# Five dense blocks in a turn of 17, with windows of six nodes, in the first sweep of a graph network

**Profile.** One profiled execution on the slowest core, in us unless ns is written; L12 is line 12 of the kernel. 1 busy time (PEld: TensorE's weight loads), 2 busy tenths in 40 slices (PEclk: granted clock), 3 DMA queues, 4 the chain that ended last, 5 costly groups with the idle time before them and its releaser, 6 DMA issues. The chain is left out here.

```text
span 4058.1 us, 63400 instructions
## 1 busy us (share of the span) xinstructions
PE 3160.5 (78%) x14944; PEld 2100.0 (52%) x14944; DVE 1872.0 (46%) x5768; ACT 771.0 (19%) x2103; POOL 2857.7 (70%) x2879
## 2 busy tenths in 40 slices
PE   6787877878788787855777778777787777777778
PEld 5454545555455554533555555555555555555457
DVE  7444444444444444465444444444444444444443
ACT  4211121211211112125111111111111111111110
POOL 2677777777777777715777777777777777777772
PEclk8899989989899998975888887888878888888889
DMA  5433333333333333335333333333333333333335
GB/s 179 123 100 100 98 100 99 99 100 99 100 99 99 101 98 100 99 124 164 106 106 107 107 107 107 107 107 107 106 107 107 107 107 107 107 106 108 106 107 159
DMA packets 237630, 443.58 MB, mean 109 GB/s; under 512 B 90540, under 2 KB 141808, under 8 KB 237468
## 3 DMA queue, kind: packets, MB, share of 16 engines
q0 software_dynamic: 135552, 370.33, 31.7%
q1 hardware_dynamic: 95408, 66.46, 5.7%
q10 hardware_dynamic: 6636, 6.40, 0.5%
HBM read 410.33 MB, written 32.64 MB: 109 GB/s over the span
## 5 line engine op out<-in xcount | busy, mean ns | idle before, releaser
L1104 POOL DMA_INDIRECT rows<-h_tab,idx x1612 | 1607.4, 997 | 496.7 <-issue 439.4
L722 POOL DMA_INDIRECT rows<-g_tab,idx x1212 | 1182.3, 975 | 430.0 <-issue 361.5
L1135 PE MATMUL bank<-rows,work 128*128 128x256 f32 x3232 | 1088.6, 496 | 447.4 <-DMA rows<-h_tab,idx 444.0
L1135 PEld LDWEIGHTS bank<-rows,work 128*128 128x128 f32 x3232 | 767.8, 249 | 654.6 <-issue 522.8
L1200 DVE TENSOR_TENSOR scratch<-scratch,fc 128x256 f32<-128x256 f32 x406 | 173.3, 427 | 893.7 <-ACT scratch L1161 893.1
L743 PE MATMUL bank<-big,work 128*128 128x256 f32 x2450 | 582.2, 387 | 0.0
L743 PEld LDWEIGHTS bank<-big,work 128*128 128x128 f32 x2450 | 449.0, 190 | 57.4
L733 PE MATMUL bank<-big 128*128 128x392 f32 x800 | 370.3, 598 | 129.2 <-DVE big L908 120.6
L1171 ACT ACTIVATE work<-bank 128x64 f32<-128x64 f32 x404 | 90.5, 224 | 1607.2 <-PE bank L1135 1607.2
L1115 PE MATMUL bank<-scratch 40*128 40x256 f32 x812 | 323.5, 482 | 7.8 <-PEq L1406 7.3
L1192 DVE TENSOR_TENSOR work<-work,scratch 128x512 f32<-128x512 f32 x405 | 281.0, 694 | 72.7 <-DVE work L1186 72.7
(11 more groups left out here) (175 smaller groups left out, 2324.2 us busy)
## 6 DMA issues: line engine op xcount, KB each, us to landing
rows<-h_tab,idx POOLq DMA_INDIRECT x1612, 2.8
rows<-g_tab,idx POOLq DMA_INDIRECT x1212
scratch<-in_emb_rows SPq DMA_DIRECT2D x101, 80.0 KB
xh_tab<-rows SPq DMA_DIRECT2D x25, 256.0 KB, 2.2
g_tab<-big SPq DMA_DIRECT2D x25, 256.0 KB, 2.4
big<-xh_tab SPq DMA_DIRECT2D x5, 1280.0 KB, 14.2
x_tab<-rows SPq DMA_DIRECT2D x25, 256.0 KB, 2.1
h_tab<-rows SPq DMA_DIRECT2D x25, 256.0 KB, 2.2
```

Source lines behind the costliest of these rows:

```text
L722: pool.indirect_dma_start(out=m.rows[:, a, j, :], out_offset=None, in_=m.g_tab, in_offset=bass.IndirectOffsetOnAxis(ap=m.idx[:, q, J * a + ...
L1104: pool.indirect_dma_start(out=m.rows[:, a, j, :], out_offset=None, in_=m.h2_tab, in_offset=bass.IndirectOffsetOnAxis(ap=m.idx[:, q, J * a ...
L1135: last = nc.tensor.matmul(sums[b], m.sel[:, b, j, :, :].rearrange("p c n -> p (c n)"), m.rows[:, a, j, :], start=(j == 0), stop=(j == J - 1))
```

**Starting point.**

- measured, median of three: 4059.59 us
- the profiled execution: its time, its span: 4060.0 us, 4058.1 us
- sweep one, about 126 to 1730 us: 1604 us
- busy in that stretch: PE, GpSimd, VectorE, ScalarE: 1295.70, 1181.96, 679.46, 273.46 us
- clock granted to TensorE in that stretch: 0.92 of full speed
- sweep two, about 1950 to 4000 us: PE, GpSimd busy: 1599.29, 1557.99 us

**Task.**

```
deg = jnp.maximum(segment_sum(ones, dst, 6250), 1.0);  deg_isqrt = deg ** (-0.5)
h = relu(layernorm(x))
# layer 0: msgs = edge_weight[:, None] * h[src]; agg = segment_sum(msgs, dst)
#          y = relu(batchnorm(agg @ w1.T)) @ w2.T * deg_isqrt;  h0 = relu(batchnorm(y)) + h
x = x + h0
h = relu(layernorm(x))
# layer 1: out = (products of h[src] with edge_attr_4 and four 64x64 matrices)
#          * (silu(edge_attr_10 @ fc_w1 / sqrt(10)) @ fc_w2 ...);  summed over dst, / 4
x = x + layer1
```

**Patch.** Sweep one gets turns of its own: 17 slots with 12 gathered and 5 dense blocks, 23 of them, and a last turn of 12 gathered blocks. A dense chunk's window has 6 nodes in place of 8. Where a slot has products, the transposition of its pair is issued in the next slot behind that slot's products. The masks are made five blocks ahead, apart from the weights (two ahead), and the columns for the look-ups are copied in the turn before. Sweep two keeps its turns and has its own number of rounds.

```diff
-DENSE = 4
-GATHERED = MACRO - DENSE
-REAL_SB = -(-E // SB_EDGES)
 SB = -(-REAL_SB // SLOTS) * SLOTS
 TURNS = SB // MACRO
 LAST_SB = SB - TURNS * MACRO
-assert LAST_SB == SLOTS and TURNS * MACRO * SB_EDGES <= E
+assert LAST_SB == SLOTS
 GROUPS = SB // SLOTS
-RUNS = TURNS * GATHERED + LAST_SB
+DENSE, GATHERED = 5, 12
+TURN1 = DENSE + GATHERED
+TURNS1 = REAL_SB // TURN1
+DENSE_SB = TURNS1 * DENSE
+assert REAL_SB == TURNS1 * TURN1 + GATHERED
+QUADS1 = GATHERED // SLOTS
+GROUPS1 = -(-TURN1 // SLOTS)
+ALL_GROUPS = TURNS1 * GROUPS1 + QUADS1
+RUNS = (TURNS1 + 1) * GATHERED
 CHUNKS = DENSE * J
-ALL_CHUNKS = TURNS * CHUNKS
-WD = 8
+ALL_CHUNKS = TURNS1 * CHUNKS
+WD = 6
+DENSE_SCALE = 5.334
+AHEAD = 5
+MASKS = 6
...
-                    link(nc.vector.scalar_tensor_tensor(m.spanmax[:, :], m.spanmax8[:, :], float(W // WD), m.spanmax[:, :],
+                    link(nc.vector.scalar_tensor_tensor(m.spanmax[:, :], m.spanmax8[:, :], DENSE_SCALE, m.spanmax[:, :],
...
+def turns_one(eng, m, body):
+
+    turns(eng, m, body, 1, TURNS1, TURN1, GATHERED)
...
-        look_ups = {u: range(4 * u, 4 * u + 4) for u in range(4)}
+        look_ups = {u: range(5 * u, 5 * u + 5) for u in range(4)}
         products = {u: range(6 * u - 24, 6 * u - 18) for u in range(4, 11)} | {11: range(42, NTILES)}
-        additions = {u: range(2 * u - 8, 2 * u - 6) for u in range(4, 12)}
-        final_additions = {1: range(0, 6), 2: range(6, 11), 3: range(11, CHUNKS)}
-        low_bits = {5 + 2 * k: range(4 * k, 4 * k + 4) for k in range(CHUNKS // 4)}
+        additions = {u: range(5 * u // 2 - 10, 5 * (u + 1) // 2 - 10) for u in range(4, 12)}
+        low_bits = {5 + 2 * k: range(5 * k, 5 * k + 5) for k in range(CHUNKS // 5)}
         evict_dense, turn_at = 11, 13
-        assert 4 * 4 == CHUNKS and 6 * 7 < NTILES
-        round_additions = (TURNS + 1) * CHUNKS + 1
+        later_turned = [u for u in products if u % 2 == 1]
...
             def step(r, i, u):
-                q, a = u // SLOTS, u % SLOTS
-                pair = gathered(i, u) and u % 2 == 1
+                q = u // SLOTS
+                pair = u < GATHERED and u % 2 == 1
                 if u in products and not last_turn(i):
                     multiply(r, i, products[u])
+                if u - 1 in later_turned and not last_turn(i):
+                    turn_pair(r, i, u - 1)
                 if pair:
                     sum_pair(r, i, u)
                 if not last_turn(i):
                     for c in look_ups.get(u, ()):
                         look_up(r, i, c)
-                if pair:
+                if pair and (last_turn(i) or u not in later_turned):
                     turn_pair(r, i, u)
                 if u == turn_at and not last_turn(i):
                     turn_dense(r, i)
-                if a == SLOTS - 1:
-                    pe.wait_ge(deg_sel, r * GROUPS + i * QUADS + q + 2)
+                if closes_group(u):
+                    rows = W if u == TURN1 - 1 else P
+                    pe.wait_ge(deg_sel, group_of(r, i, q) + 2)
                     pe.sem_inc(mark_pe, 1)
-                    nc.tensor.matmul(deg, m.deg_hiw[:, :], m.deg_lo[:, :], start=False, stop=False).then_inc(deg_done, 1)
-                pe.wait_ge(sel_ready, sb_of(r, i, u) + 2)
+                    nc.tensor.matmul(deg, m.deg_hiw[0:rows, :], m.deg_lo[0:rows, :], start=False, stop=False).then_inc(deg_done, 1)
+                pe.wait_ge(mask_ready, sb_of(r, i, u) + 2)
                 pe.sem_inc(mark_pe, 1)
-                count_edges((u + 1) % SLOTS)
+                count_edges(0 if u == TURN1 - 1 or last_turn(i) and u == GATHERED - 1 else u + 1)
...
+            def mask(t, u, count):
+
                 rel = m.rel[:, bass.ds(t, 1), :].rearrange("p t j -> p (t j)")
-                nc.vector.tensor_tensor(m.maskb[:, slot], m.iota[:, :].unsqueeze(1).to_broadcast([P, J, W]),
+                nc.vector.tensor_tensor(m.maskb[:, u % MASKS], m.iota[:, :].unsqueeze(1).to_broadcast([P, J, W]),
                                         rel.unsqueeze(2).to_broadcast([P, J, W]), ALU.is_equal).then_inc(mask_ready, 1)
+
+            def select(t, u, count):
+
                 dve.wait_ge(mask_ready, count + 1)
-                if in_run:
-                    w = m.w_edge[:, bass.ds(wrapped * J, J)]
-                    nc.vector.tensor_tensor(m.sel0[:, slot], m.maskb[:, slot], w.unsqueeze(2).to_broadcast([P, J, W]),
-                                            ALU.mult).then_inc(sel_ready, 1)
...
             def step(r, i, u):
-                q, a = u // SLOTS, u % SLOTS
-                t, g = i * MACRO + u, sb_of(r, i, u)
-                if u == 0:
-                    groups = 1 if last_turn(i) else QUADS
-                    if not last_turn(i):
-                        for k, src in enumerate((m.code, m.w8[:, :])):
-                            nc.vector.tensor_copy(m.cols[:, k, :], src[:, bass.ds(i * CHUNKS, CHUNKS)])
-                    nc.vector.tensor_copy(m.window_at[:, 0, 0:groups], m.window_hi[:, bass.ds(i * QUADS, groups)])
-                    nc.vector.tensor_copy(m.window_at[:, 1, 0:groups], m.window_lo[:, bass.ds(i * QUADS, groups)]
-                                          ).then_inc(cols_ready, 1)
-                    dve.wait_ge(cols_ready, r * (TURNS + 1) + i + 1)
-                    dve.sem_inc(mark_d, 1)
+                q = u // SLOTS
+                g = sb_of(r, i, u)
+                if not last_turn(i):
+                    if u == 0:
+                        dve.wait_ge(cols_ready, r * (TURNS1 + 1) + i + 1)
+                    for c in look_ups.get(u, ()):
+                        look_up(r, i, c)
                 dve.wait_ge(count_ready, g + 1)
                 dve.sem_inc(mark_d, 1)
-                select(t + 2, (u + 2) % SLOTS, g + 2, gathered(i, (u + 2) % MACRO))
-                if last_turn(i):
-                    before = len(final_additions.get(1, ())) if u == 2 else 0
-                    if u == 2:
-                        add_pair(r, i, 1, before)
-                    if u in final_additions:
-                        add_dense(r, i, final_additions[u], u // 2)
-                    if a == SLOTS - 1:
-                        degrees(r, i, q)
-                        add_pair(r, i, 3, CHUNKS)
-                    return
-                for c in look_ups.get(u, ()):
-                    look_up(r, i, c)
-                if a == SLOTS - 1:
+                v, t = beyond(i, u + AHEAD)
+                mask(t, v, g + AHEAD)
+                v, t = beyond(i, u + 2)
+                if v < GATHERED:
+                    select(t - SB if last_turn(i) and t >= SB else t, v, g + 2)
+                if u == 1:
+                    groups = QUADS1 if last_turn(i) else GROUPS1
+                    nc.vector.tensor_copy(m.window_at[:, 0, 0:groups], m.window_hi[:, bass.ds(i * GROUPS1, groups)])
+                    nc.vector.tensor_copy(m.window_at[:, 1, 0:groups], m.window_lo[:, bass.ds(i * GROUPS1, groups)]
+                                          ).then_inc(window_ready, 1)
+                if closes_group(u):
+                    dve.wait_ge(window_ready, r * (TURNS1 + 1) + i + 1)
                     degrees(r, i, q)
                 if u % 2 == 0 and 2 <= u <= GATHERED:
-                    add_pair(r, i, u - 1, min(max(2 * u - 8, 0), CHUNKS))
+                    add_pair(r, i, u - 1, sum(len(c) for v, c in additions.items() if v < u))
                 if u in additions:
                     add_dense(r, i, additions[u], u // 2)
+                if last_turn(i):
+                    if u == GATHERED - 1:
+                        add_pair(r, i, u, CHUNKS)
+                    return
                 if u in low_bits:
                     dve.wait_ge(build_ready, chunk_of(r, i, CHUNKS) + 2)
                     dve.sem_inc(mark_d, 1)
                     low(i + 1, low_bits[u])
-
-            rounds = dve.value_load(m.rounds_i[0:1, 0:1], min_val=1, max_val=KROUND)
+                if u == 4:
+                    dve.wait_ge(build_ready, chunk_of(r, i, CHUNKS) + 2)
+                    dve.sem_inc(mark_d, 1)
+                    columns(i + 1)
```

More of the change, by code:

```diff
@@ L53 @@
 NEIGHBOURS = 16.0
-DST_TILES = -(-SB // P)
-TILE_TURNS = P // MACRO
+DST_TILES = -(-RUNS // P) + -(-DENSE_SB // P)
+DENSE_TILE = DST_TILES - 1
+assert DENSE_TILE * P >= RUNS and DENSE_SB <= P and DST_TILES * P >= SB
+TILE_ROWS = tuple(min(P, RUNS - P * k) for k in range(DENSE_TILE)) + (DENSE_SB,)
 f32, i32, bf16 = mybir.dt.float32, mybir.dt.int32, mybir.dt.bfloat16
@@ L320, in tables @@
                     for k in range(DST_TILES):
-                        rows = min(P, SB - P * k)
-                        sp.dma_start(m.dst_f[0:rows, k, :].bitcast(i32), dst_rows[P * k:P * k + rows, :]).then_inc(dst_in[k], 16)
+                        rows = TILE_ROWS[k]
+                        sp.dma_start(m.dst_f[0:rows, k, :].bitcast(i32), dst_rows[sum(TILE_ROWS[:k]):sum(TILE_ROWS[:k]) + rows, :]).then_inc(dst_in[k], 16)
```

(151 more changed lines are left out.)

146 lines of the change are left out of this document (79 added, 67 removed).

**Estimate beforehand.** GpSimd's gathers, about 1.27 us each, were taken to bound sweep one. Fewer gathers (76), two fewer turns with products (5) and shorter waits (14) sum to 95 us less: 3,965 us, range 3,925 to 4,005.

**After the run.** Run time went down by 3.0%.

The changed kernel takes 3935.44 us (median of four runs, 3934.14 to 3938.09) against 4059.83 us for the kernel before: 124.4 us less, a ratio of 0.9695 (0.9678 to 0.9712). All of it lies in sweep one. The first fence is the table of stretches of the changed kernel (stretch, its length; busy us and count of PE, PEld, VectorE, ScalarE and GpSimd; granted clock, DMA share, GB/s).

What follows compares the result with a forecast made beforehand.

Steps and rivals of the forecast that it cites:

- The gathers set the pace: Sweep one: GpSimd's 1,212 gathers, about 1.27 us each back to back, bound it; only 68.5 us of waits fall to TensorE.
- 60 gathers are 76 us, all on the path, and nothing on the other engines has to grow: Sweep one: 303 gathered blocks become 288, 60 x 1.27 = 76 us less, with no added work on other engines.
- Most of that is not what GpSimd waits for: Sweep one: TensorE's waits of 65.7, 38.8 and 31.6 us in fifteen turns mostly do not delay GpSimd; 15 to 30 us gained.
- by a quarter to a half: Sweep one: expected fall of GpSimd's 40.0 us of waits in fifteen turns, 15 to 30 us over the sweep.
- The sum: 95 us: Whole kernel: 76 + 5 + 14 = 95 us less, giving 3,965 us.
- the term for gathers (76): Sweep one: 60 gathers fewer at 1.27 us each, 76 us less.
- The term for waits (5 + 14): GpSimd in sweep one: some 5 us from two fewer turns with products, 14 us from round trips taken out.
- all waits of GpSimd gone: Whole kernel: the case in which GpSimd no longer waits at all, some 3,915 us.
- twice the waits: Whole kernel: the case in which GpSimd's waits double, about 4,045 us.
- A second round, near 5,470 us: Sweep one: a dense chunk spanning more than six nodes forces another round, near 5,470 us; slower given 0.10.

**Why the time came out inside the range, and the reason given was half wrong.**

**What the change does, by the runs.** The main cause is that TensorE's order of work, with its waits for VectorE and ScalarE, set the length of a turn before, and was shortened until the gathers set it; only then do 60 gathers fewer count. Neither half alone brings the 124 us. With the new composition alone (12 gathered and 5 dense blocks, windows of six nodes) the kernel took 4050 us, 10 less than before. With the transposition moved alone, in the old composition, it took 4007 us, about 55 less, and stood at the gathers' pace: 1.279 us for each of 1,212. With everything it takes 3935 us, some 70 us less again, which is about what 60 gathers at 1.28 us (77 us) bring where TensorE no longer binds.

**The gathers set the pace: wrong for the kernel before.** The prediction read it from GpSimd's record, 0.957 us for a gather and 0.30 us of its own issue to the next, and only 68.5 us of waits for TensorE. With a quarter of the gathers left out of the kernel before it took 4052.8 us, 7 less, and GpSimd waited 489.1 us. A nearly full engine was not the limit; by itself it would have been through the sweep about 3% sooner than TensorE. The sign was in the trace before: TensorE waited 2.5 us for gathered rows in the whole sweep, so it was never late for want of them, and GpSimd's waits came at the same few places of a turn, each time for TensorE's sums. For the changed kernel the statement is right: there GpSimd issues without waiting, TensorE waits 83.5 us for rows, and a quarter of the gathers less brings 72 us.

**60 gathers are 76 us, all on the path, and nothing on the other engines has to grow: right in size, wrong in its condition.** The new composition lowers the floor that the gathers set by 77 us, but it lengthens TensorE's turn from 63.4 to 66.4 us. The fifth slot without products accounts for most of that: it took 2.65 us, 1.81 of them waiting for VectorE. With TensorE's order unrelieved, 10 us are left of the 77.

**"Most of that is not what GpSimd waits for": the step that failed.** The prediction named the waits of TensorE for look-up rows, evicted pairs and edge counts, and let them count for 15 to 30 us. They were part of the order that set the turn. In the old composition the move of the transposition alone, which takes away the waits for evicted pairs, gave about 55 us. In the new one, going back on masks and look-ups (masks two blocks ahead, the columns for the look-ups copied in their own turn, the look-ups behind the masks on VectorE) costs 68 us (4003 against 3935). Going back on the transposition there costs only 19 us (3955 against 3935), although the waits it brings back come to about 62 us, as TensorE then has 58.7 us of waiting for rows in the 23 turns to take them up. GpSimd's waits fell from 68.5 to 10.4 us, not by a quarter to a half.

**The sum: 95 us against 124 us measured.** By the gathers' pace after (1.284 us) the term for gathers (76) came out at 77. The term for waits (5 + 14) came out at 47; that is the whole miss. That the time lies in the range is partly luck: the largest term was worked out as if the gathers set the pace before, and it came true only because the same change relieved TensorE by more than the prediction allowed. The prediction's own case for that, all waits of GpSimd gone, was 3,915 us, 10 us under the range; the waits did nearly all go, and the time was 3935. Two of its figures are slightly off: 700 to 1600 us holds 14 turns of look-ups, not fifteen (448 passes at 32 a turn), and twice the waits would add up to 4,052 us, not 4,045. Nothing hangs on either.

**A second round, near 5,470 us: did not occur.** 920 look-up passes, two for each of 460 chunks, are one round.

The Trainium skill, in Perfetto Trace Analysis, section Optimization Strategy, says to look for the gaps on the engine one means to speed up, to find which semaphore each waits on, and to make those dependencies start sooner. This case's trace agrees where the engine is TensorE: 295.6 us of its gaps in the sweep before are four waits, and the change shortens three of them, to 58.2, 3.4 and 1.3 us, while the fourth, for degree rows, grows from 54.2 to 102.9. In the same page of the Trainium skill the section Identifying the Most-Contended Engine picks the engine by occupancy, and counts that a fair measure of how near its limit an engine is for GpSimd, but not for TensorE's matmuls. Here busy time would not have told the two apart (PE 1295.70 and GpSimd 1181.96 of 1604 us, and GpSimd's issue comes on top), and leaving out work of one did.

Still open: how the 68 us of masks and look-ups divide between the two, and what they would bring in the old composition; neither was tried.

**What to carry to other kernels.**

When two engines feed each other through a few buffers, ask which one waits for the other's product. In the kernel before, TensorE hardly ever did (2.5 us in 1604) and set the pace, although GpSimd was full to 97%; with the transposition moved and masks and look-ups as before, both waited and each bound in a part of the turn. A wait no longer than the engine's own issue, 0.3 us here, is none. Then take a quarter of the suspected work away and look: waits that grow by as much say that it was not the limit. A change that lowers one engine's floor and one that shortens the other's order have to be timed together as well as apart: here the lower floor alone was worth 10 us, the shorter order alone stopped at the old floor after about 55, and the two together brought 124.

**What the runs showed of the hardware.**

A gather of 128 rows has the same median on GpSimd, 957 to 960 ns, in all the runs whose gathers are shown here, with 1,212 of them back to back or with 489 us of waiting between 909. The granted TensorE clock in sweep one, a mean over the stretch, was 0.92 of full speed before and 0.89 in the changed kernel, whose sweep is 124 us shorter: the shorter sweep did not come from a higher clock. A look-up pass of 294 columns in place of 392, 25% fewer, took 367 ns of busy time in place of 463 (337.7/920 and 370.3/800), 21% less, so that the 20 look-ups of a turn, two passes each, cost it what 16 did.
